# First layer of a two-layer decoder computed by row tiles, with the first tile's norm chain placed inside the head loop

### What does this kernel compute?

```python
x = _layernorm(x + _L0_attn_ref(x, L0_attn_Wqkv, L0_attn_WO))      # 16 heads of 16, rope, causal
x = _layernorm(x + _L0_xattn_ref(x, ctx, Wq, bq, Wk, bk))          # x @ softmax(q k^T) of the context
x = _layernorm(x + _L0_ffn_ref(x, weight, bias))
x = _layernorm(x + _L1_attn_ref(x, Wq, Wk, Wv, Wo))                # 16 heads of 128, 4 key heads
x = _layernorm(x + _L1_xattn_ref(ctx, x, ...))                     # state space scan of the context
x = _layernorm(x + _L1_ffn_ref(x, input2, scale, scale1))          # float8 weights

def _L0_ffn_ref(x, weight, bias):
    rms = sqrt(mean(x * x, -1) + EPS); xn = x / rms
    gamma = mean(abs(weight), -1)
    w_ternary = clip(round(weight / (gamma + EPS)), -1, 1)
    x_scale = max(abs(xn), -1) / 127
    x_q = clip(round(xn / (x_scale + EPS)), -127, 127)
    return (x_q @ w_ternary.T) * gamma * x_scale + bias
```

### Which lines change?

The first layer's loop no longer walks over heads but over 12 units: four units of four heads for row tile 0, then eight units of two heads for row tile 1. Each unit fills a PSUM bank of 512 columns, with two banks in rotation instead of three. Tile 0's half of the input is loaded first, and only tile 0 is rotated and split before the scores begin; tile 1 follows inside the loop. Tile 0's chain (output projection, context product, second norm, quantiser, feed-forward) runs at given steps of the loop, its third norm just behind it, ahead of tile 1's chain. The norm functions take one tile at a time. The numbers of matmuls on zeros and their places change, and the ternary weights' transposes and the row of their scales share one bank. The core of the diff, in which the three engine programs are given without the lines that go:

```diff
-WARM = {"loads": 8, "rope": 7, "rows": 1, "quant": 15, "ffn": 15, "end": 15, "float8": 10}
+WARM = {"loads": 8, "first": 3, "late": 2, "norm": 3, "rows": 2, "quant": 13, "ffn": 9, "end": 15, "float8": 10}
 WIDE = 4
-QK_T = {0: (3, 4), 1: (5, 6), 2: (7,)}
-
-AT0 = {"energy": 1, "ctx_max": 2, "ctx_exp": 3, "silu": 4, "ctx_norm": 4, "ctx_T": 5, "weights": 6, "ssm_x": 8, "ssm_dt": 9,
-       "soft_in": 10, "soft_abs": 11, "softplus": 12, "float8": 7}
+
+
+QUADS = H // 4
+UNITS0 = QUADS + PAIRS
+QK_STEP = {3: 0, 4: 1, 6: 2, 8: 3}
+STEPS0 = UNITS0 + 2
+
+AT0 = {"energy": 2, "ctx_max": 2, "ctx_exp": 3, "ctx_norm": 4, "scales": 3, "ctx_T": 5, "silu": 5, "weights": 6,
+       "norm": 5, "attn_T": 6, "attn_out": 7, "r1_T": 8, "ctx_out": 9, "quant": 10, "tern": 10, "ssm_x": 10, "xq_T": 12, "ssm_dt": 12, "ffn": 13}
+FLOAT8 = {4: 0, 5: 1, 6: 2, 7: 3, 8: 4, 9: 5, 12: 6}
...
+def unit(u):
+
+    return (0, range(4 * u, 4 * u + 4)) if u < QUADS else (1, range(2 * (u - QUADS), 2 * (u - QUADS) + 2))
...
-                load(f"qk_{k}", xT[:, k, :], dram["xT"][k * P:(k + 1) * P, :])
+                load(f"qk_{k}", xT[:, k, 0:P], dram["xT"][k * P:(k + 1) * P, 0:P])
                 load(f"qk_{k}", w_qk0[:, k, :], dram["w_qk0"][k * P:(k + 1) * P, :])
             load("early", early[:, :], dram["early"])
+            load("x_rest", xT[:, :, P:T], dram["xT"].rearrange("(k p) t -> p k t", p=P)[:, :, P:T])
...
+            def scores_a(u):
+                t, heads = unit(u)
+                bk, width = sc[u % 2], (t + 1) * P
+
+                j = heads[0] // 4
+                pe.wait_ge(qkT_bank[t][j].free, qkT_bank[t][j].after(f"qkT{t}_{j}"))
+                if u == 0:
                     pe.wait_ge(other_rows, 2)
-                if h == 0:
                     pe.wait_ge(s_const, 4)
-                wait_free(bk, f"head{h}")
-                for t in range(TT):
-                    dst = bk.ap[:, t * P:t * P + (t + 1) * P]
+                wait_free(bk, f"unit{u}")
+                for i, h in enumerate(heads):
+                    p, dst = h // 2, bk.ap[:, i * width:(i + 1) * width]
                     mm(dst, qT0[:, p, h % 2, t * P:(t + 1) * P], kT0[:, p, 0:t + 1, :], True, False)
                     ins = mm(dst[:, t * P:(t + 1) * P], ident_h[:, :], causal[:, :], False, True)
                 ins.then_inc(bk.full, 1)
...
+            def values_a(u):
+                t, heads = unit(u)
+                pe.wait_ge(tp[u % 2].free, tp[u % 2].after(f"unit{u}"))
+                if u == 0:
                     pe.wait_ge(ov.free, ov.after("v"))
                     pe.wait_ge(v_ones, 1)
-                pt = probsT0[:, h % 3, :]
-                n = min(WIDE, H - h)
-                hs = slice(h * VH0, (h + n) * VH0)
-
-                def heads(t):
-                    return v0[:, t * H + h:t * H + h + n, :].rearrange("p n d -> p (n d)")
-
-                ins = mm(ov.ap[:, hs], pt[:, 0:P], heads(0), True, True)
-                if h == H - 1:
-                    ins.then_inc(ov.full, 1)
-                mm(work[1].ap[:, hs], pt[:, P:2 * P], heads(0), True, False)
-                ins = mm(work[1].ap[:, hs], pt[:, 2 * P:3 * P], heads(1), False, True)
-                if h == H - 1:
-                    ins.then_inc(work[1].full, 1)
+                bk = attn_bank[t][0]
+                for i, h in enumerate(heads):
+                    n = min(WIDE, H - h)
+                    for k in range(t + 1):
+                        at = (i * (t + 1) + k) * P
+                        ins = mm(bk.ap[:, h * VH0:(h + n) * VH0], probsT0[:, u % 2, at:at + P],
+                                 v0[:, k * H + h:k * H + h + n, :].rearrange("p n d -> p (n d)"), k == 0, k == t)
+                if heads[-1] == H - 1:
+                    ins.then_inc(bk.full, 1)
...
+            pe.wait_ge(s_w["early"], 16)
+            for j in range(2):
+                qk_transposes(0, j)
             ctx_qk()
+            for s in range(STEPS0):
+                if s < UNITS0:
                     scores_a(s)
+                if s == 0:
+                    for j in range(2, QUADS):
+                        qk_transposes(0, j)
+                    ssm_in()
+                if s in QK_STEP:
+                    qk_transposes(1, QK_STEP[s])
+                if s == AT0["ctx_out"]:
+                    rows_add(0, "r1_T", "ctx_out", r1T, xattnT)
+                if s == AT0["ffn"]:
+                    ffn_a(0)
+                if s == UNITS0 + 1:
+                    keep_warm("late", sc[1])
+                if 0 <= s - 2:
+                    values_a(s - 2)
+                if 1 <= s <= 2:
+                    keep_warm("first")
+                if s == UNITS0:
+                    keep_warm("late", sc[1])
+                if s == AT0["r1_T"]:
+                    r1_rows_T(0)
+                if 0 <= s - 1 < UNITS0:
+                    probs_T_a(s - 1)
                 if s == AT0["energy"]:
                     energy()
+                if s == AT0["ctx_T"]:
+                    ctx_T()
+                if s == AT0["attn_T"]:
+                    rows_first(0)
+                    attn_rows_T(0)
+                if s == AT0["attn_out"]:
+                    attn_out_a(0)
+                if s == AT0["tern"]:
+                    tern_rows()
                 if s == AT0["ssm_x"]:
                     ssm_x()
+                if s == AT0["xq_T"]:
+                    xq_rows_T(0)
                 if s == AT0["ssm_dt"]:
                     ssm_dt()
 
+            rows_first(1)
+            keep_warm("norm", sc[1])
+            attn_rows_T(1)
+            keep_warm("rows", sc[1])
+            attn_out_a(1)
+            x3_rows_T(0)
+            keep_warm("rows", sc[1])
+            r1_rows_T(1)
+            keep_warm("rows", sc[1])
+            rows_add(1, "r1_T", "ctx_out", r1T, xattnT)
+
+            keep_warm("quant", sc[1])
+            xq_rows_T(1)
+            ffn_a(1)
+            keep_warm("ffn", sc[1])
+            x3_rows_T(1)
...
+            qkT_drain(0, 0)
+            qkT_drain(0, 1)
             drain(ov, "v", v0[:, :, 0:DH0], ov.ap[:, :].rearrange("p (n d) -> p n d", d=DH0))
+            for s in range(STEPS0):
+                if s == 0:
+                    qkT_drain(0, 2)
+                    act.wait_ge(s_w["late"], 16)
+                    act.wait_ge(sc[2].full, sc[2].filled("ssm_in"))
+                    copy(conv_in[:, :, DC - 1:], sc[2].ap[:, :].rearrange("p (e t) -> p e t", e=EH), half[:, 1:2]).then_inc(time_scaled, 1)
+                if s in QK_STEP and QK_STEP[s] % 2 == 0:
+                    qkT_drain(1, QK_STEP[s])
+                if s < UNITS0:
                     exp_a(s)
+                if s == 0:
+                    high_a(1)
+                if s % 2 == 1 and s - 1 < UNITS0:
+                    drain_a(s - 1)
+                if s == 1:
+                    ctx_bias()
+                if 0 <= s - AT0["silu"] < 2:
                     silu_exp(s - AT0["silu"])
+                if s - AT0["silu"] == 1:
+                    silu_exp(2)
                 if s == AT0["ctx_exp"]:
                     ctx_exp()
                 if s == AT0["weights"]:
                     nc.scalar.activation(a_neg[:, :, :], a_log[:, :, :], ACT.Exp).then_inc(a_exp, 1)
+                if s == AT0["attn_T"]:
+                    first_tile("attn_T", attn0T)
+                if s == AT0["attn_out"]:
+                    drain(ov, "attn_out", r1[:, 0, :], ov.ap[:, 0:D])
+                if s == AT0["r1_T"]:
+                    first_tile("r1_T", r1T)
+                if s == AT0["ctx_out"]:
+                    rows_2(0)
+                if s == AT0["tern"]:
+                    act.wait_ge(sc[2].full, sc[2].filled("tern"))
+                    copy(gamma_row[:, :], sc[2].ap[:, D:2 * D])
+                    drain(sc[2], "tern", w_ternT[:, :, :].rearrange("p k n -> p (k n)"), sc[2].ap[:, 0:D].bitcast(BF16))
+                if s == AT0["xq_T"]:
+                    first_tile("xq_T", xq0T)
+                if s == AT0["ssm_dt"]:
+                    softplus_in()
+            root_of_variance("norm_3_0", 1, 0)
+            first_tile("x3_T", x3T)
+            softplus_exp()
+            softplus_ln()
+            rows_2(1)
             decays(0)
             decays(1)
+            root_of_variance("norm_3_1", 1, 1)
             decays(2)
...
+            def max_a(u):
+                t, heads = unit(u)
+                bk = sc[u % 2]
+                dve.wait_ge(bk.full, bk.filled(f"unit{u}"))
+                v.tensor_reduce(neg_max0[:, t, heads[0]:heads[-1] + 1], bk.ap[:, :].rearrange("p (h n) -> p h n", h=len(heads)), AX_X,
+                                ALU.max, negate=True).then_inc(max0, 1)
...
+            def quant_round(t):
+
+                c_inv, rstd2, root_q = q0[:, 2, t:t + 1], roots2[:, 5, t, 0:1], roots2[:, 5, t, 1:2]
+                v.tensor_scalar(resid[:, t, :], z2[:, t, :], root_q, c_inv, ALU.mult, ALU.mult).then_inc(dve_step, 1)
```

(155 more changed lines are left out.)

414 lines of the change are left out of this document (130 added, 284 removed).

### Where does the old version spend its time?

How to read it: one execution, slowest core, us unless ns; L and a number is a source line. 1 busy time by engine, 2 the same in 40 slices (tenths; PEclk the granted TensorE clock), 3 DMA queues, 4 the chain that set the end, 5 groups by cost and what they waited for, 6 DMA issues and landing times.

```text
span 170.3 us, 2417 instructions; the slowest of 8 cores (169.6 to 170.3 us)
## 1 busy us (share of the span) xinstructions
PE 155.2 (91%) x774; PEld 117.7 (69%) x777; DVE 122.2 (72%) x292; ACT 92.8 (54%) x260; POOL 80.7 (47%) x74
## 2 busy tenths in 40 slices
PE   6898879999999788899999999999999999999940
PEld 2265759989977345665888888888888888784410
DVE  4089878989546997869679977797696755107693
ACT  3027968848805845035466363667949488811401
POOL 6913994494894002910001947399988360600000
PEclk9999999999999999888888888888888888888885
DMA  5999789920077750000000000000000000000000
GB/s 107 243 258 245 229 325 282 321 72 4 14 130 217 241 140 0 0 0 2 4 0 0 0 0 0 0 4 4 0 0 0 0 0 0 4 0 0 0 2 31
DMA packets 9548, 12.26 MB, mean 72 GB/s; under 512 B 1048, under 2 KB 7872, under 8 KB 9280
## 3 DMA queue, kind: packets, MB, share of 16 engines
q1 hardware_dynamic: 9392, 11.98, 25.2%
q10 hardware_dynamic: 144, 0.13, 0.2%
HBM read 11.95 MB, written 0.16 MB: 71 GB/s over the span
## 4 chain that ended last, share of the span: by engine, by line
PE 62%; DVE 27%; ACT 3%; DMA 3%; issue 2%; SPq 1%; DVEq 0%
PE sc L360 27%; PE work L360 13%; PE ov L360 11%; PE tp L364 7%; DMA first<-in_w_qk 3%; PE tp L360 3%; DVE neg_max L1057 2%; DVE wide L1044 2%; DVE stats L995 1%; DVE wide L1264 1%; DVE qk_rot L1034 1%; DVE rope_b L1372 1%; DVE inner L1257 1%; DVE turn L1027 1%; DVE turn L1022 1%
## 5 line engine op out<-in xcount | busy, mean ns | idle before, releaser
L1610 POOL TENSOR_TENSOR drive<-drive,wide 128x512 f32<-128x512 f32 x8 | 10.2, 1274 | 34.6 <-DVE drive L1123 34.6
L856 ACT ACTIVATE probs<-sc,neg_max 128x256 f32<-128x256 f32 x32 | 14.9, 469 | 19.3 <-DVE neg_max L1394 19.3
L360 PE MATMUL sc<-second,first 128*128 128x256 f32 x64 | 21.9, 455 | 0.5 <-DVE first L1377 0.5
L360 PE MATMUL sc<-w_o,inner 128*128 128x256 f32 x64 | 19.5, 437 | 0.0
L1603 POOL TENSOR_TENSOR drive<-du,wide 128x1024 f32<-128x1024 f32 x8 | 18.8, 2357 | 0.5
L1394 DVE TENSOR_REDUCE neg_max<-sc 128x2 f32<-128x512 f32 x16 | 11.0, 684 | 10.2 <-PE sc L360 10.2
L360 PE MATMUL work<-x3T,w_q 128*128 128x256 f32 x64 | 17.5, 426 | 0.0
L360 PE MATMUL ov<-first,v 128*128 128x256 f32 x56 | 17.1, 436 | 0.0
L360 PEld LDWEIGHTS sc<-second,first 128*128 128x128 f32 x64 | 12.6, 222 | 5.1 <-issue 2.5
L360 PEld LDWEIGHTS work<-x3T,w_q 128*128 128x128 f32 x64 | 13.8, 216 | 2.4
L728 ACT ACTIVATE probs<-probs,inv 128x256 f32<-128x256 f32 x32 | 14.4, 503 | 0.0
(11 more groups left out here) (260 smaller groups left out, 342.4 us busy)
## 6 DMA issues: line engine op xcount, KB each, us to landing
w_q<-in_w_q SPq DMA_DIRECT2D x1, 2048.0 KB, 16.0
w_o<-in_w_o SPq DMA_DIRECT2D x1, 2048.0 KB, 21.1
wide<-rows_scratch SPq DMA_DIRECT2D x4, 512.0 KB, 10.9
wide<-rows_scratch SPq DMA_DIRECT2D x4, 256.0 KB, 11.8
first<-in_w_qk SPq DMA_DIRECT2D x2, 256.0 KB, 4.6
w_f<-in_w_f SPq DMA_DIRECT2D x2, 256.0 KB, 8.4
w_k<-in_w_k SPq DMA_DIRECT2D x1, 512.0 KB, 9.2
w_v<-in_w_v SPq DMA_DIRECT2D x1, 512.0 KB, 11.3
```

The costliest lines, as they stand in the source:

```text
L360: return pe.matmul(out_, lhsT, rhs, start=first, stop=last)
L856: ins = nc.scalar.activation(probs1[:, h % 3, t, :], bk.ap[:, t * T:(t + 1) * T], ACT.Exp, bias=neg_max1[:, h, t:t + 1], accum_out=sums1[: ...
L1610: g.tensor_tensor(st, st, c_rep[:, k, :, :], ALU.mult).then_inc(pool_step, 1)
```

### How long did it take before?

| | |
|---|---|
| time, median of 2 runs | 172.04 us (171.94 to 172.15) |
| profiled execution: time | 172.14 us |
| profiled execution: span of the slowest core | 170.3 us |
| busy over the span: PE, DVE, ACT, POOL | 155.2, 122.2, 92.8, 80.7 us |
| chain that ended last: PE, DVE | 62%, 27% of the span |

### Did it help?

Change in run time: +7.1%.

The changed kernel takes 184.24 us, median of 11 (183.31 to 191.93), against 171.96 us before on the same chip (median of 10). The ratio is 1.071, with an interval of 1.069 to 1.074: 7% slower, where 169.0 us was forecast. Some executions, as the one of 191.93 us, have one die slower than the other at a lower granted clock, and the ratio goes by those without this.

A forecast was written before the change was run, and what follows sets the result against it. VectorE and TensorE in the head loop, then the chain of small row operations, set the end. Scores 3.8 us earlier, loop end 3.5 us later, chain 5.4 us shorter: near 2 us gained, plus 1 us; 169.0 us, range 165.6 to 172.6.

The forecast's parts named there:

- First scores at 14.3 us: Start of the first layer: tile 0 rotated and split alone lets the scores begin at 14.3 us, 3.8 us earlier.
- VectorE's work in the loop, 33 us: Head loop: tile 1's rotation and splits and tile 0's norm chain, added to 24 us, make 33 us of VectorE.
- with 3.5 us idle: Head loop: VectorE's assumed idle time beside its 33 us of work; the loop ends near 51 us, 3.5 us later.
- counter-argument: Head loop: maxima waiting behind norm operations stall TensorE 0.4 us in each of 14 steps, 5.6 us; time 174.6 us.
- the likeliest case: Whole kernel: the point forecast of 169.0 us, from a gain near 2 us by the chain's end and 1 us more.
- The chain behind the loop, 12.9 us: Norm chain after the head loop: one tile left, 18.3 less about 5.4 us, so 12.9 us, ending at about 63.7 us.
- The third norm of tile 0 in waits: Behind the head loop: tile 0's third norm fits into waits; no size of its own given.
- The second layer and the tail unchanged: After the first layer: the second layer, bound by TensorE, and the tail stay as they are.
- The 1 us to be had there from waits and clock: Second layer: it gets a little more done before the clock falls, put at 1 us more gain.

### Why was the prediction wrong?

The forecast was 169.0 us, 3 us faster; the kernel took 184.24 us, 12.3 slower. The main cause is the first layer's head loop, 13.6 us longer from the first scores to tile 1's row transposes (31.2 to 44.8 us), against 3.9 us that the earlier start gives. On core 2, whose clock is full throughout the loop in both kernels, the loop from the first scores to the last values went from 30.3 to 43.1 us: 5.7 us more of real TensorE work, in a loop in which TensorE had been busy for 28.67 of 30.3 us, 2.4 us of matmuls on zeros ("zeros" below) and 4.7 us more of TensorE's idle time. A second, smaller one is a collision of VectorE with GpSimd in tile 1's chain, worth 4.7 us of time when it was removed.

**First scores at 14.3 us: right.** They came at 14.16 us on core 4 (18.07 before). The gain is real to the end: with both tiles rotated first again, the changed kernel took 181.75 us in place of 178.6 on the same chip.

**VectorE's work in the loop, 33 us: right, and the wrong bound.** It had 33.4 us from the first scores to the last values. The step that failed is the one that turned work into length: "33 us of VectorE, and with 3.5 us idle" the loop was to end near 51 us, with no term for the work added to TensorE. The loop took 43.1 us against the 36.7 us forecast (14.3 to 51), and VectorE idled 9.7 us.

- TensorE's work was not summed at all, though the prediction had read it at 4.92 and 5.00 of 5 us and called it without much room. Before, it was busy 28.67 of 30.3 us in the loop, 95%: it was the bound. After, it is 36.73 us, by itself as long as the forecast loop. The 8.1 us added are 2.4 us of zeros and 5.7 us of real work: projections and transposes of tile 0's chain, the context projections, the ternary weights.
- Its idle time went from 1.6 to 6.4 us. Each step is a serial round over three engines: maximum, exponentials and drain, values. In the step with tile 0's quantiser ahead of a maximum the chain of waits of core 2 has 4.3 us in a row without TensorE (48.50 to 52.77 us); ScalarE's waits for maxima rose from 3.9 to 9.0 us in the loop. The prediction's counter-argument was that with two score banks and a lag of one step each maximum behind a norm operation stalls TensorE, 0.4 us in each of 14 steps, 5.6 us. It was left out of the likeliest case, and its time, 174.6 us, lies outside the stated range. That its 5.6 us come near the 4.7 us measured is luck in part: with all of tile 0's norm work taken out of the loop TensorE still idled 5.8 us of 39.9, and ScalarE still waited 8.1 us for maxima. With the lag longer by one step it idled 4.6 us.
- No single part carries the 12.8 us of loop. A lag longer by one step took 1.7 us off, tile 0's chain behind the loop 3.2 (2.6 us of it TensorE's busy time), tile 1's rotation ahead of it 1.1. All three at once took 5.3 us off and left 37.8 us, with VectorE back at 24.4 us of work. The other 7.5 us belong to the loop that remains, 12 units on two banks: 2.6 us more of real TensorE work, 2.8 us of zeros and 2.1 us more of TensorE's idle time. How the last two, 4.9 us, divide between the banks, the units' form and the zeros themselves stays open: no kernel with a third score bank or without the zeros was run.
- A longer lag removed ScalarE's waits for maxima (9.0 to 2.9 us) and gave 1.7 us, because ScalarE then waited 5.8 us for transposes. A list of waits tells who was late, not what the time would be without it.

**The chain behind the loop, 12.9 us: wrong.** It was forecast 5.4 us shorter than before, having one tile in place of two (51 us and 12.9 us make 63.9 us for its end, where the prediction writes 63.7; on core 4 that end, 65.76 us before, came at 76.89 us). From tile 1's row transposes to the second layer's first scores it took 23.5 us against 22.2, so 6.7 us were missing. The operations that were to be cheaper were not:

- Three VectorE operations of 0.16, 0.17 and 0.41 us took 1.15, 1.12 and 1.36 us, each ending within 0.15 us of a two-input operation of GpSimd's softplus that ran beside it: 2.9 us, on the path. The Trainium skill, page "SBUF — State Buffer", section "Who interferes with whom", has the mechanism: VectorE and GpSimd share one pair of ports as an exclusive lock for a whole instruction, taken by a VectorE instruction that reads two inputs in SBUF, or by one such as `tensor_scalar` in a two-port mode. The trace agrees in that all three were held for about the rest of GpSimd's instruction; whether the two TENSOR_SCALAR among them ran in a two-port mode no row shows. Before the change GpSimd had ended the softplus at 52.2 us, ahead of the like operations of the norm (from 55 us), which took 0.17 us each.
- Waiting for them TensorE idled 4.40 us on core 2, its granted clock was 0.71 in the 5 us from 70 on (0.51 on core 4), between its levels of 2.4 and 1.2 GHz, and nine zeros ahead of the last transposes took 3.33 us (4.04 on core 4) where 2.10 us suffice at full clock.
- With the softplus behind the norms, the query tables ahead of it and the decays spread, the second layer started 4.1 us earlier and the time fell from 178.6 to 173.9 us on the same chip. Holding the softplus alone shortened the chain just as much (18.1 to 13.95 us), but the kernel took 1.109 of the time before in place of 1.078, as the query tables and decays then came late.

**The third norm of tile 0 in waits: nearly.** Its residual and statistics stand between the last values and tile 1's attention norm on the chain of waits; from the last values to tile 1's row transposes it is 1.7 us, 1.0 before (core 2).

**The second layer and the tail unchanged: right,** 98.8 and 99.2 us on core 4. The 1 us to be had there from waits and clock was not.

In sum, on core 4: -3.9 + 13.6 + 1.3 + 0.4 = 11.4 us, the difference of its spans (170.3 and 181.7 us). After the softplus is put right, 8.3 us remain over before; 7.3 of them are there when the second layer starts (78.08 us, 70.75 before, on core 2), where the longer loop outweighs the early start and a chain that is now 3.5 us shorter.

### What carries over to other kernels?

Before work is moved "beneath" a loop, sum each engine's work in it, not only the engine whose work moves: a loop of 30.3 us whose TensorE is 95% busy has 1.6 us of room, and 5.7 us of matmuls don't fit. One step of a chain of waits shows how a delay passes through a round of engines, not what its cause costs the loop: the quantiser ahead of a maximum looked like 4.3 us in one step, and with all of tile 0's chain taken out of the loop TensorE idled only 0.6 us less. Only the loop without the suspect tells its price. When a chain moves in time, look at what GpSimd does in its new place, and after the fix at what the held GpSimd work now delays.

### What did the runs show of the hardware?

- A VectorE operation of one column took 1.15 us beside a two-input GpSimd operation (both then ended within 0.02 us), 0.16 us without. Beside GpSimd's one-input TENSOR_SCALAR (67.56 to 69.05 us) a VectorE operation with two inputs in SBUF took 0.32 us in place of 0.15 us, and the next such one 0.16 us, as without it. By the Trainium skill, page "SBUF — State Buffer", section "Who interferes with whom", these should wait for the whole instruction as well, as GpSimd reads SBUF there too; the measurement differs and decides: in this stretch waits of near 1 us stood only beside GpSimd's two-input operations.
- The same two kernels took 171.96 and 184.24 us on one chip and 165.6 and 178.6 us on another; the ratios are 1.071 and 1.078. Only comparisons within a chip bear a difference of a few per cent.
